# Splitting the last round of a node batch at the join of two batches, in a four-network graph kernel on one core

### Which function is being tuned?

```
x = _layernorm(x + gnn0(x, edges16, src, dst))       # attention
x = _layernorm(x + gnn1(x, src, dst))                # three SAGE layers with layer norms
x = _layernorm(x + gnn2(x, edges4, src, dst))        # two GRU rounds
x = _layernorm(x + gnn3(x, edges32, src, dst))       # MLP messages, node product Wn

def _layernorm(x, axis=-1, eps=1e-05):
    m = jnp.mean(x, axis=axis, keepdims=True)
    v = jnp.var(x, axis=axis, keepdims=True)
    return (x - m) / jnp.sqrt(v + eps)
```

### What does the change do?

At a join inside a step the last node round is cut in two. Row product, centring, squares and sums stay ahead of the next batch's first round. The reciprocal root of the deviation on ACT and the scaling on DVE move to the head of that batch's second round. The centred rows go to W in place of Z, and ACT waits for the sums (`row_variance`) before the next batch writes R. At the last batch of a step the two halves still run one after the other. The copying, products and norms are otherwise the same, and so is the number of instructions of work.

```diff
             for _, nodes, i in order:
-                stream, count, rounds = (node, n_node, ROUNDS["nodes"]) if nodes else (edge, n_edge, ROUNDS[ph])
-                next(stream)
-                if 0 < i < count - 1 and i % (rounds - 1) == 0:
-                    next(stream)
+                streams, rounds = (nodes_of, ROUNDS["nodes"]) if nodes else (edges_of, ROUNDS[ph])
+                k, joint = i // (rounds - 1), i % (rounds - 1) == 0
+                if joint and k > 0:
+                    next(streams[k - 1])
+                if nodes and k > 0 and i % (rounds - 1) == 1:
+                    next(streams[k - 1])
+                if k < len(streams):
+                    next(streams[k])
+                if nodes and k == len(streams):
+                    next(streams[k - 1])
...
 # PE
                     row_product(ph, t, bs, order, [(X, wc["wn"])], ["normed5"])
+                    yield
...
 # ACT
                 if not is_nodes(ph):
                     yield
+                elif t[1] > 0:
+                    for b in bs:
+                        wait(act, ph, "row_variance", (t[0], t[1] - 1), b)
                 norm_of(ph, t, bs, 0)
...
-                    row_norm(ph, t, bs)
+                    row_squares(ph, t, bs, "row_centred", W)
+                    yield
+                    row_rstd(ph, t, bs)
...
 # DVE
-                    row_norm(ph, t, bs, 0, lambda b: wait_stored(dve, ph, t, b, 0))
+                    row_centred(ph, t, bs, 0, W)
+                    row_sums(ph, t, bs)
+                    yield
+                    row_scaled(ph, t, bs, W, lambda b: wait_stored(dve, ph, t, b, 0))
```

More of the change, by code:

```diff
@@ L324, in take_turns @@
             fresh()
-            edge = (None for at, bs in pairs for _ in edge_rounds(at, bs))
-            node = (None for j in range(batches) for _ in node_rounds((t, j)))
+            edges_of = [iter(edge_rounds(at, bs)) for at, bs in pairs]
+            nodes_of = [iter(node_rounds((t, j))) for j in range(batches)]
             n_edge, n_node = (ROUNDS[ph] - 1) * len(pairs) + 1, (ROUNDS["nodes"] - 1) * batches + bool(batches)
@@ L334, in take_turns @@
             for _, nodes, i in order:
-                stream, count, rounds = (node, n_node, ROUNDS["nodes"]) if nodes else (edge, n_edge, ROUNDS[ph])
-                next(stream)
-                if 0 < i < count - 1 and i % (rounds - 1) == 0:
-                    next(stream)
-            assert next(edge, "over") == "over" and next(node, "over") == "over"
+                streams, rounds = (nodes_of, ROUNDS["nodes"]) if nodes else (edges_of, ROUNDS[ph])
[8 more added lines that the diff above has]
+                    next(streams[k - 1])
+            for stream in edges_of + nodes_of:
+                assert next(stream, "over") == "over"
         def each_step(eng, ph, edge_rounds, node_rounds=None, peel=False, fresh=lambda: None):
@@ L1041, in row_norm, with row_centred @@
             def row_norm(ph, t, bs, bias_id, rows_free):
+                row_centred(ph, t, bs, bias_id, Z)
+                row_sums(ph, t, bs)
+                row_scaled(ph, t, bs, Z, rows_free)
+            def row_centred(ph, t, bs, bias_id, centred):
                 row = brow[:, bias_id:bias_id + 1, :].to_broadcast([P, Q, P])
@@ L1044, in row_norm @@
                     wait(dve, ph, "row_product", t, b)
-                    v.tensor_tensor(Z[b][:, :].rearrange("p (q f) -> p q f", q=Q),
+                    v.tensor_tensor(centred[b][:, :].rearrange("p (q f) -> p q f", q=Q),
                                     PA[b][:, :].rearrange("p (q f) -> p q f", q=Q), row, ALU.add)\
                         .then_inc(sem_of(ph, "row_centred"), per(ph))
-                row_sums(ph, t, bs)
-                row_scaled(ph, t, bs, Z, rows_free)
             def row_sums(ph, t, bs):
```

### What does the profiler show before the change?

One profiled execution on the slowest core, in us unless ns is written; L12 is line 12 of the kernel. 1 busy time (PEld: TensorE's weight loads), 2 busy tenths in 40 slices (PEclk: granted clock), 3 DMA queues, 4 the chain that ended last, 5 costly groups with the idle time before them and its releaser, 6 DMA issues.

```text
span 4930.4 us, 54065 instructions
## 1 busy us (share of the span) xinstructions
PE 3903.3 (79%) x11439; PEld 1839.2 (37%) x11439; DVE 3101.3 (63%) x4476; ACT 2726.2 (55%) x4062; POOL 2518.1 (51%) x2768
## 2 busy tenths in 40 slices
PE   4989899898787777876878889978887778788631
PEld 2444444443333333333434434433343333344431
DVE  3766776666877778775757767756565566554431
ACT  2766666666666666663545556645555555455310
POOL 5343342425777777207747656454415333277376
PEclk9999999999999998998999999989999999899765
DMA  4211111112232332219947535423333333143431
GB/s 59 50 60 49 62 54 48 54 47 65 58 82 57 79 79 61 68 45 122 159 90 188 139 113 161 148 78 100 99 82 91 99 90 99 53 125 102 132 114 36
DMA packets 615179, 430.81 MB, mean 87 GB/s; under 512 B 428655, under 2 KB 431897, under 8 KB 614967
## 3 DMA queue, kind: packets, MB, share of 16 engines
q1 hardware_dynamic: 462473, 360.80, 24.5%
q0 software_dynamic: 76800, 64.99, 8.3%
q10 hardware_dynamic: 75714, 3.14, 1.6%
HBM read 252.30 MB, written 180.01 MB: 88 GB/s over the span
## 4 chain that ended last, share of the span: by engine, by line
PE 26%; issue 9%; POOL 9%; ACT 6%; DVE 6%; DMA 0%; POOLq 0%; DVEq 0%; ACTq 0%; SPq 0%
PE PA L510 10%; PE PB L501 6%; POOL rows L1705 6%; POOL out L1777 3%; PE PB L510 2%; ACT Z L757 1%; ACT R L757 1%; PE PA L542 1%; PE PA L487 1%; ACT R L748 1%; ACT L740 1%; PE PB L487 1%; PE PB L495 1%; PE PA L480 1%; PE PA L534 1%
## 5 line engine op out<-in xcount | busy, mean ns | idle before, releaser
L1705 POOL DMA_INDIRECT rows<-table,gi x1000 | 985.7, 986 | 383.0 <-issue 281.2
L501 PE MATMUL PB<-R,mean_block 128*128 128x512 f32 x1726 | 894.3, 633 | 129.1 <-ACT R L748 114.8
L750 ACT ACTIVATE R<-PB,eps 128x512 f32<-128x512 f32 x863 | 593.1, 687 | 326.9 <-PE PB L501 326.1
L1705 POOL DMA_INDIRECT rows<-in_x,gi x600 | 605.5, 1009 | 212.7 <-issue 170.7
L501 PEld LDWEIGHTS PB<-R,mean_block 128*128 128x128 f32 x1726 | 288.4, 195 | 720.8 <-issue 546.0
L748 ACT ACTIVATE R<-PA,bcent 128x512 f32<-128x512 f32 x569 | 382.6, 687 | 293.0 <-PE PA L510 285.1
L510 PE MATMUL PA<-Y,wcentred 128*128 128x512 f32 x888 | 471.3, 634 | 92.1 <-DVE Y L1097 92.0
L1038 DVE SCALAR_TENSOR_TENSOR X<-PA,bcent,R 128x512 f32<-128x512 f32 x321 | 239.9, 750 | 463.1 <-ACT R L750 452.2
L1107 DVE SCALAR_TENSOR_TENSOR R<-PA,bias,R 128x512 f32<-128x512 f32 x296 | 220.7, 750 | 442.9 <-PE PA L542 255.1
L510 PE MATMUL PA<-X,centre 128*128 128x512 f32 x592 | 330.6, 661 | 101.1 <-ACT X L812 101.1
L1657 POOL COPY gi<-src_slot 128x8 int32 (+1 forms) x125 | 32.0, 256 | 733.1 <-PE PA L487 286.4
(11 more groups left out here) (274 smaller groups left out, 7625.9 us busy)
## 6 DMA issues: line engine op xcount, KB each, us to landing
SAME<-same_d SPq DMA_DIRECT2D x175, 256.5 KB
table<-rows_o SPq DMA_DIRECT2D x150, 256.0 KB, 2.2
table<-rows_o SPq DMA_DIRECT2D x300, 128.0 KB, 2.9
X<-state SPq DMA_DIRECT2D x150, 256.0 KB
DEG<-inv_degree_d SPq DMA_DIRECT2D x100, 256.0 KB
rows<-in_x SPq DMA_DIRECT2D x98, 256.0 KB
out<-rows_o SPq DMA_DIRECT2D x98, 256.0 KB, 3.0
state<-X SPq DMA_DIRECT2D x75, 256.0 KB, 2.0
```

Source lines behind the costliest of these rows:

```text
L501: mm(PB[b][:, :], mean_block[:, :], R[b][:, :], start=True, stop=True)\
L750: lambda b: fn(R[b][:, :], PB[b][:, :], ACT.Abs_reciprocal_sqrt, bias=eps[:, :]))
L1705: g.indirect_dma_start(to[b][:, c * D:c * D + D], None, from_, column_of(gi[b], 8 * k + j))\
```

### How fast was the old version?

| | |
|---|---|
| profiled execution | 4932.19 us, span 4930.4 us |
| PE busy | 3903.3 us (79%) |
| DVE busy | 3101.3 us (63%) |
| ACT busy | 2726.2 us (55%) |
| POOL busy | 2518.1 us (51%) |
| src, 350 to 525 us: PE, DVE, ACT | 159.40, 122.03, 118.72 us of 175 |
| d0, 1500 to 1800 us: PE, DVE, ACT | 238.23, 228.40, 190.52 us of 300 |

### Did it help?

Change in run time: -0.5%.

The changed kernel takes 4907.91 us (median of 5 runs, 4904.2 to 4916.32) against 4934.35 us (5 runs, 4926.99 to 4938.12): ratio 0.995, 95% interval 0.9936 to 0.9965. That is faster by some 26 us; the profiled execution took 4906.44 us.

The account below looks back on a forecast made before the run. It took the engines' fixed order as the bound, with TensorE idle at joins until ScalarE's copy. Gains of 5 us in src and some 2 in d0, about 7 off 4936, gave 4929 us, range 4918 to 4941.

Parts of the forecast that it names:

- The copy, and TensorE behind it, come 1.1 us earlier at each join: Joins of two node batches in src and d0: with the roots out of the way, copy and centring product start 1.1 us earlier.
- At most 13 us: Upper limit of the gain: six joins in src and six in d0, 12 x 1.1 = 13 us, or 0.27%.
- About 0.3 us is given back in src: Roots and scaling ahead of src's second node round cost about 0.3 us per join, leaving 6 x 0.8 = 5 us.
- VectorE sets the pace in d0, and the scaling takes back what the join saved: In d0 scaling delays VectorE's edge work by about the join's saving; 0 to 0.5 us gained per join, some 2 us.
- The way to slower: Scaling delays VectorE's d0 scans and src gamma products 1.3 us per join: about 4947 us; slower by over 0.2% had chance 0.14.

### Why was the prediction wrong?

The forecast was 4929 us with a floor of 4918, and faster by over 0.2% had been given a chance of 0.33; the kernel takes 4907.91 us against 4934.35, 0.5% less.

The mechanism at the join was right, but the sum left out what it does to TensorE's clock. The copy of the next batch no longer stands behind the old batch's reciprocal roots, and TensorE starts the centring product earlier. With nothing moved but that copy, ahead of the roots on ScalarE, the kernel took 4904.72 us against 4935.74: the whole gain.

- **"The copy, and TensorE behind it, come 1.1 us earlier at each join"**: 1.18 us in both phases (2.75 to 1.57 us of wait in src, 2.46 to 1.28 in d0), 14.3 us in sum. Right.
- **"At most 13 us"**: the step that failed. The sum priced idle time only and took the matmuls' durations as given, so it put the change of TensorE's clock at nothing without a reason. TensorE's matmuls in src were busy for 1034.69 us before and 1026.60 after, and 1035.69 and 1023.89 in a second pair of profiles: 8 to 12 us less for the same work. Six waits 1.18 us shorter make 7 us of the 13.5 to 19 us by which src shrank; the rest is matmuls that no longer run at half the clock (1.2 in place of 2.4 GHz). A group of four that took 3.43 us behind the long wait takes 1.96 us now, and one 80 us later, with the same 2.16 us of wait ahead, went from 3.37 to 1.96 us.
- **"About 0.3 us is given back in src"**: hardly anything was. From the row product of a join on, TensorE was still 1.15 us ahead 80 matmuls after the centring product (37.17 us before, 695.89 to 733.06; 36.02 after, 686.45 to 722.47; the clock was up in both). The forecast of 5 us for src was too low by a factor of about three: with the change in src alone and undone in d0 the kernel took 4917.64 us, 18 us less than before.
- **"VectorE sets the pace in d0, and the scaling takes back what the join saved"**: right, at all six joins. From the row product to VectorE's next scan, a running maximum over the edges, it was 20.30 us before where the clock was up and 19.95 to 20.18 after, so 0.1 to 0.35 of 1.18 us is kept, as forecast (0 to 0.5); with the scaling left in the first round and only the copy moved it was 19.12 to 19.32. d0 as a whole still became 4.6 to 5.5 us shorter, not 2. Its matmuls were busy for 2.8 and 5.8 us less in the two pairs, and where the clock was low behind a join of d0 before (two joins in one trace, one in the other) the way to the scan took 1.4 to 1.6 us more; so half of it or more goes with the clock. With the change in src alone, in whose trace the clock was up behind all six joins of d0, d0 was already 2 to 2.5 us shorter than before (990.3 us); whether that is chance is not shown.
- **The way to slower**, scaling that costs 1.3 us at every join, did not come about: in src VectorE has room for it, and at the joins of d0 it took back 0.8 to 1.1 us of a saving of 1.18.

So the main cause of the measured 26 us is that one copy on ScalarE starts 1.1 us earlier at each join and TensorE waits 1.18 us less for it. In src TensorE's idle time fell by 6 to 7 us and its busy time, at the same work, by 8 to 12, over two pairs of profiles; src and d0 together became 19.0 and 23.8 us shorter. The clock part, the larger one in src, is shown for src as a whole-phase effect: three traces with the copy behind the roots have src at 1140.0 to 1142.8 us, and five with the copy ahead of them in src at 1123.8 to 1127.5. What is not shown is why the clock falls less often with the earlier copy and its shorter step (174 us in place of 177). The waiting at the joins alone does not decide it: with those waits filled by products that nobody reads, the clock stayed up behind every join, but 80 us behind them it was still low in five of six steps, and src remained at 1140 us (4930.02 us in all, ratio 0.999); with the same waits filled in the changed kernel src took 1126.4 us (4913.32 in all). In the first pair of profiles another 7 us came from the start and from phases without a change; the second pair did not repeat them.

### What carries over to other kernels?

A copy that frees the busiest engine should stand ahead of work whose result nobody waits for yet; here two small activations of 0.30 us and a wait for another engine stood ahead of it, and reordering one engine was enough (4904.72 us). Moving the scaling on VectorE as well brought nothing more, and where VectorE sets the pace it cost about 1 us at each join. A saving on TensorE's path is priced in two currencies: idle time from the brackets of the timeline, and the half clock behind waits; look for groups that take 3.4 us here and 1.96 us there before calling the idle time the most there is to gain. Filling a gap with work that nobody needs was no substitute for closing it: 4930.02 us against 4907.91.

### What did the runs show of the hardware?

TensorE's clock fell to half (1.2 of 2.4 GHz) behind waits of 2.2 to 2.8 us, but not behind each of them: over 10 us around one join of src it was granted at 0.83 of full behind a wait of 2.75 us, and at 1.00 behind one of 1.56 us. Of two identical waits of 2.16 us one was followed by four matmuls in 3.37 us and the other by the same four in 1.96. At the twelve joins in src and d0 the centring product ran slow six and two times behind waits of 2.46 to 2.75 us (the kernel before, two profiles) and never behind waits of 1.28 to 1.57 us (the changed kernel, two profiles); behind the five waits of 7.5 to 8 us ahead of the first node batch of a step of src it ran slow in every trace, 3.7 us for four matmuls. Filling the waits at the joins of two batches with unread products kept the clock up there and did not take away the fall elsewhere: 16 matmuls of 128 columns took 3.16 us some 80 us behind the join, where the changed kernel takes 1.95, and src stayed as long as before. The Trainium skill, page "TensorE: Matmul & The Clock Gate", "What's actually happening", says that the engine's recent busyness sets its clock and that half rate is the default; the rows shown agree in kind, since their half-speed groups stand behind waits, and they add that the length of the last wait alone does not decide.
